# Reordering a step of grouped attention: the whole query projection ahead of the values, the maxima's transpose behind the key piece

## The chip, the cores and the metric

The kernel runs on one core of one Trainium2 chip. The metric is the device time of one execution in microseconds (us). The trace names the engines PE (TensorE, matmuls), PEld (TensorE's weight loads), DVE (VectorE), ACT (ScalarE), POOL (GpSimd) and SP (SyncE, which issues most DMAs).

## The reference

Gated cross attention with a mixture of low-rank experts behind it, for 8 batches of 256 positions with 1024 channels, in float32. There are 32 query heads of 32 channels, and 8 key and value heads, so four query heads share one key head.

```python
def block(x, ctx, ...):
    x = x + tanh(g_xattn) * attention(layernorm(x), ctx, ctx)
    x = x + tanh(g_ffn) * experts(layernorm(x))

def attention(query, key, value):
    Q, K, V = query @ Wq + bq, key @ Wk + bk, value @ Wv + bv   # 32, 8 and 8 heads of 32
    w = softmax(Q K^T / sqrt(32))                               # per query head, 256 x 256
    return (w V) @ Wo + bo
```

The experts' part (a 1024 x 1024 product, a top-2 gate over 8 experts of rank 16) comes behind the attention of all batches. The change doesn't touch it.

## The kernel before

**Precision.** Each float32 operand of the large products is split into a high part (hi, rounded) and a low part (lo, what is left). A product is three matmuls: hi by hi, hi by lo, lo by hi.

**Order of the work.** The attention part runs over batches `b`, and in each over eight steps `s`, one for each key head (a *unit* is one key head of one batch with its four query heads). The last batch has an order of its own. Each step works on several units at once:

- *Scores* of the unit after (`scores(*n1, f)`, four fills f of a bank `sc`, two matmuls each). VectorE reduces each fill to maxima (`score_max`). Fill f needs the maxima of fill f - 2, as there are two banks.
- *Maxima.* VectorE splits them (`maxima`: the cast at L1220 and the subtraction at L1222), TensorE transposes them into bank `sc[0]` (`maxima_t`), ScalarE copies them out (`maxima_out`) and sends them by two DMAs into two rows of `Qstack` (`maxima_in`), so that the next product subtracts them.
- *Transposed scores* of the unit itself (`scores_t`, four fills of the banks `tb`). ScalarE takes their exponentials (`exps`), GpSimd adds the two chunks of keys (`add_chunks`, once for each pair of fills, L544).
- *Values* of the unit before (`pv`): 16 matmuls with 32 columns against V (L759), then 8 against ones for the row sums (L763), which need both additions. VectorE divides (`y_out`: reciprocal L1228, product L1232), SyncE stores (`store_y`).
- *Queries* for a unit four ahead (`q_proj`, two halves of 12 matmuls, L661). ScalarE takes the high part (`q_hi`), VectorE the low part (`q_lo`), SyncE sends them out and brings them back in another layout (`queries_out`, `queries_in`).
- *Key pieces* of the next batch (`kv_piece`, 12 matmuls, L627 and L631; the eight pieces of a batch go one to a step).

**The next batch's input.** In steps 0 and 1 ScalarE and GpSimd split the next context (`ctx_hi`, `ctx_lo`, L535). VectorE takes the layer norm's statistics of the next x (`ln_stats`, first half in step 1, second in step 2). From them GpSimd computes the factor and the shift (`rstd_of`, `shift_of`), in step 2, ahead of that step's `add_chunks`:

```python
for s in range(NKV):
    if s == 2 and not last:
        rstd_of(b + 1)
        shift_of(b + 1)
    add_chunks(b, s, 0)
    add_chunks(b, s, 1)
```

ScalarE applies both in step 3 (`x_apply`); TensorE transposes the result in step 4 (`x_transpose`, four fills, 4 transposes each, in place of a projection), and `x_hi` and `x_lo` split it. Step 5 projects three halves.

**What sets the order.** Each engine runs its own list in the order written, and engines wait for each other by semaphores. [...] The functions that hold the order are the `batch` functions of the five engines.

Of the kernel before, what the change touches and what calls it, by code (L numbers as in the profile page):

```python
# [53 lines left out]
X_FILLS = 4  # L54
# [3 lines left out]
AHEAD = 4  # L58
XT_STEP = NKV - AHEAD
# [24 lines left out]
def build(nc, x, ctxT, wq, wkv, wo, fwT, lbT, bq, bk, bv, bo, bb, gx, gf, out):  # L84
    ctx_ = ExitStack()
    with ctx_:
# [234 lines left out]
        def _(sp):  # L321
# [106 lines left out]
            def batch(b, first, last):  # L428
                for s in range(NKV):
                    u1 = unit_before(b, s, 1, first)  # L430
                    if last and s == 0:
                        load_wo(0)
                    if not (first and s == 0) and s <= XT_STEP:
                        sp.wait_ge(st_full, E_FILLS * unit(b, s))
                        sp.sem_inc(slots_read, 1)
                    if s <= XT_STEP:
                        queries_in(b, s + AHEAD - 1)
                    elif s >= XT_STEP + 2 and not last:
                        sp.wait_ge(st_full, E_FILLS * unit(b, s))
                        sp.sem_inc(slots_read, 1)  # L440
                        if s == XT_STEP + 2:
                            queries_in(b + 1, 0)
                        queries_in(b + 1, s - XT_STEP - 1)
                    if s == (0 if last else 1):
                        keys_in(b, 1)
                    if s == 4 and not last:
                        keys_in(b + 1, 0)
                    if s == 0 and not last:
                        sp.wait_ge(ctx_used, b + 1)
                        load_ctx(b + 1, 0)  # L450
                        sp.wait_ge(pj_full, pj_x(b, X_FILLS - 1) + 1)
                        load_x(b + 1, 0)
                    if s == 1 and not last:
                        sp.wait_ge(kv_full, KV_FILLS * (b + 1))
                        load_ctx(b + 1, 1)
                        load_x(b + 1, 1)
                    if last and s == 0:
                        load_wo(1)
                        sp.wait_ge(kv_free, KV_FILLS * (B - 1) + 2)
                        for n in range(2):  # L460
                            sp.wait_ge(y_st[n], DMA * NKV // 2)
                        for c in range(TC):
                            load_y(0, c)
                    if last and s == 2:
                        load_wo(2)
                    if last and s == 4:
                        load_wo(3)
                    if u1:
                        store_y(*u1)
                    for q in q_made(b, s, last):  # L470
                        queries_out(*q)
                    if s == 3 and not last:
                        keys_out(b + 1, 0)
                    if s == 6 and not last:
                        keys_out(b + 1, 1)
                    if last and s >= XT_STEP:
                        first_loads(s)
# [132 lines left out]
        def _(pe):  # L610
# [210 lines left out]
            def batch(b, first, last):  # L821
                for s in range(NKV):
                    u1 = unit_before(b, s, 1, first)
                    n1 = unit_after(b, s, last)
                    if n1:
                        scores(*n1, 0, last or first and s == 0)
                        scores(*n1, 1)
                    if s < XT_STEP:
                        q_proj(b, s + AHEAD, 0)
                    elif last:  # L830
                        first_o(2 * (s - XT_STEP))
                    elif s == XT_STEP:
                        x_transpose(b + 1, 0)
                        x_transpose(b + 1, 1)
                    elif s == XT_STEP + 1:
                        q_proj(b + 1, 0, 1)
                        q_proj(b + 1, 1, 0)
                    else:
                        q_proj(b + 1, s - XT_STEP, 0)
                    if n1:  # L840
                        scores(*n1, 2)
                        scores(*n1, 3)
                    if s == XT_STEP and not last:
                        kv_piece(b + 1, s - 1)
                        x_transpose(b + 1, 2)
                        x_transpose(b + 1, 3)
                    if u1:
                        pv(*u1)
                    if last:
                        scores_t(b, s, 0)  # L850
                        scores_t(b, s, 1)
                        if n1:
                            maxima_t(*n1)
                        if s < XT_STEP:
                            q_proj(b, s + AHEAD, 1)
                        else:
                            first_o(2 * (s - XT_STEP) + 1)
                        if s == 0:
                            kv_piece(b, KV_PIECES - 1)
                        scores_t(b, s, 2)  # L860
                        scores_t(b, s, 3)
                        continue
                    if s < XT_STEP:
                        q_proj(b, s + AHEAD, 1)
                    elif s > XT_STEP:
                        q_proj(b + 1, s - XT_STEP, 1)
                    maxima_t(*n1)
                    scores_t(b, s, 0)
                    scores_t(b, s, 1)
                    if s == 0:  # L870
# [2 lines left out]
                        q_proj(b + 1, 0, 0)  # L873
                    else:
                        kv_piece(b + 1, s - 1)
                    scores_t(b, s, 2)
                    scores_t(b, s, 3)

# [82 lines left out]
        def _(act):  # L961
# [116 lines left out]
            def batch(b, first, last):  # L1078
                for s in range(NKV):
# [21 lines left out]
                    for q in q_made(b, s, last):  # L1101
                        q_hi(*q)
                    if not last:
                        maxima_out(*n1)
                        exps(b, s, 0)
                        exps(b, s, 1)
                        maxima_in(*n1)
                    exps(b, s, 2)
                    exps(b, s, 3)
                    if s < 2 and not last:  # L1110
                        ctx_hi(b + 1, s)

# [44 lines left out]
        def _(dve):  # L1157
# [136 lines left out]
            def batch(b, first, last):  # L1294
                for s in range(NKV):
# [5 lines left out]
                        score_max(*n1, 0)  # L1301
                        score_max(*n1, 1)
                    if s == XT_STEP and not last:
                        x_lo(b + 1, 0)
                        x_lo(b + 1, 1)
                    if n1:
                        score_max(*n1, 2)
                        score_max(*n1, 3)
                        maxima(*n1)
                    if s in (3, 5) and not last:  # L1310
                        k_lo(b + 1, (s - 3) // 2)
                    if s == XT_STEP and not last:
                        x_lo(b + 1, 2)
                        x_lo(b + 1, 3)
                    if s == 2 and not last:
                        ln_stats(b + 1, 1)
                    if last and s == NKV - 1:
                        for n in WO_ROWS[s]:
                            wo_lo(n)
                    if u1:  # L1320
                        y_out(*u1)
                    if s == 1 and not last:
                        ln_stats(b + 1, 0)
                    if last and s < NKV - 1:
                        for n in WO_ROWS[s]:
                            wo_lo(n)
# [1 line left out]
                        y_lo(0, YLO_STEPS.index(s))  # L1328
                    if last and s == NKV - 1:
                        x_plus_bias(0, 0)  # L1330
                    for q in q_made(b, s, last):
                        q_lo(*q)

            all_batches(dve, batch)

# [174 lines left out]
```

## Time and profile before

| | us |
|---|---|
| median of three runs | 991.14 (990.59 to 992.78) |
| the profiled execution | 990.58 |
| its span, first to last instruction | 988.8 |
| TensorE busy | 962.8 (97%) |
| VectorE busy | 656.8 (66%) |
| ScalarE busy | 302.9 (31%) |
| GpSimd busy | 244.4 (25%) |

The attention part of the seven batches in question runs from about 44 to 505 us. A matmul's time in the trace includes its way through a pipeline, so its rows overlap; the chain of work that ended last gives them without overlap. "Idle before" in a row is the time in which its engine did nothing, with what ended it.

### The profile page before, as it was taken

To read this page: it belongs to the slowest core of one execution; us is meant where nothing else is said; L and a number is where in the kernel's file an instruction comes from. 1 tells how busy PE (TensorE), PEld (TensorE's weight loads), DVE (VectorE), ACT (ScalarE), POOL (GpSimd) and SP (SyncE) were. 2 spreads that over 40 slices of the span, in tenths; PEclk is the share of its full clock that TensorE was granted. 3 is DMA by queue.
4 is the path that set the end of the run, shared out by engine and by line. 5 is a ranking of instruction groups with operands and counts; after the bars stand their busy time and mean duration, and the time that the engine had idled before them with its cause. 6 is when DMAs were issued, how large, how long until landed. Compare 5 with 4: busy or idle time off the path is not lost.

```text
span 988.8 us, 19535 instructions
## 1 busy us (share of the span) xinstructions
PE 962.8 (97%) x7056; PEld 843.9 (85%) x7056; DVE 656.8 (66%) x1203; ACT 302.9 (31%) x563; POOL 244.4 (25%) x234
## 2 busy tenths in 40 slices
PE   7899999999999999999998999999999999999997
PEld 7788888888888888888886588999999999999997
DVE  6487786877877878879778996454455455544543
ACT  5354353453543534434445551011100111100100
POOL 3352442533524435335333340000000000000000
PEclk9999999999999999999999999999999999999999
DMA  9753643635545436355376741111111111111111
GB/s 299 233 158 118 183 152 112 194 96 173 158 123 178 153 107 197 96 160 170 114 202 182 248 159 65 64 64 64 64 64 64 48 50 50 55 51 64 64 43 43
DMA packets 97408, 120.70 MB, mean 122 GB/s; under 512 B 9312, under 2 KB 80096, under 8 KB 96864
## 3 DMA queue, kind: packets, MB, share of 16 engines
q1 hardware_dynamic: 92528, 117.50, 37.6%
q10 hardware_dynamic: 4848, 2.76, 1.0%
q8 instruction: 21, 0.34, 0.1%
q14 instruction: 11, 0.09, 0.0%
HBM read 81.96 MB, written 37.75 MB: 121 GB/s over the span
## 4 chain that ended last, share of the span: by engine, by line
PE 82%; DVE 10%; DMA 3%; issue 2%; POOL 1%; ACT 1%; SPq 1%; ACTq 0%; DVEq 0%; POOLq 0%
PE sc L777 16%; PE pj L661 15%; PE pj L908 13%; PE kvb L908 6%; PE sc L728 6%; PE pvb L759 6%; PE tb L746 5%; PE kvb L631 4%; PE kvb L627 3%; PE pvb L763 2%; DVE rsum L1228 2%; DVE negmax L1208 2%; PE pj L944 2%; DMA Wkv_raw<-wkv 1%; DVE W_lo L1236 1%
## 5 line engine op out<-in xcount | busy, mean ns | idle before, releaser
L544 POOL TENSOR_TENSOR psum_k<-probT 128x512 f32<-128x512 f32 x128 | 166.8, 1304 | 308.8 <-ACT probT L990 308.8
L1208 DVE TENSOR_REDUCE negmax<-sc 128x2 f32<-128x512 f32 x256 | 164.7, 685 | 87.6 <-PE sc L728 87.4
L661 PE MATMUL pj<-xnT,W_hi 128*128 128x256 f32 x960 | 180.8, 287 | 0.0
L661 PEld LDWEIGHTS pj<-xnT,W_hi 128*128 128x128 f32 x960 | 147.1, 188 | 21.0 <-issue 19.8
L990 ACT ACTIVATE probT<-tb 128x512 f32<-128x512 f32 x256 | 137.4, 587 | 66.5 <-PE tb L746 66.3
L777 PE MATMUL sc<-W_hi,yhl 128*128 128x512 f32 x480 | 154.6, 398 | 0.0
L661 PE MATMUL pj<-xnT,W_lo 128*128 128x256 f32 x480 | 134.5, 280 | 0.0
L908 PE MATMUL pj<-Wb_hi,x2T 128*128 128x386 f32 x512 | 134.0, 342 | 0.0
L1228 DVE RECIPROCAL rsum<-pvb 128x256 f32<-128x256 f32 x64 | 111.9, 1749 | 2.7 <-PE pvb L763 2.6
L777 PEld LDWEIGHTS sc<-W_hi,yhl 128*128 128x128 f32 x480 | 90.0, 188 | 21.7 <-issue 0.4
L728 PE MATMUL sc<-Kstack,Qstack 96*128 96x256 f32 x512 | 89.6, 292 | 8.1 <-DMA Kstack<-k_scratch 4.5
L777 PE MATMUL sc<-W_lo,yhl 128*128 128x512 f32 x240 | 94.8, 395 | 0.0
L908 PEld LDWEIGHTS pj<-Wb_hi,x2T 128*128 128x128 f32 x512 | 93.2, 188 | 0.5
L728 PEld LDWEIGHTS sc<-Kstack,Qstack 96*128 96x128 f32 x512 | 76.2, 191 | 20.3 <-DVE negmax L1208 8.4
L590 POOL TENSOR_TENSOR veps<-mv,eps 128x1 f32<-128x1 f32 x16 | 5.3, 328 | 352.6 <-DVE mv L1349 352.6
L981 ACT ACTIVATE Qhl<-pj,bq_sb 128x256 fp32r<-128x256 f32 x64 | 30.4, 475 | 202.0 <-PE pj L661 197.4
L661 PEld LDWEIGHTS pj<-xnT,W_lo 128*128 128x128 f32 x480 | 90.5, 189 | 0.0
L746 PE MATMUL tb<-Qstack,Kstack 98*128 98x512 f32 x256 | 85.8, 416 | 1.2 <-DMA Qstack<-mT 1.2
L908 PE MATMUL pj<-Wb_lo,x2T 128*128 128x386 f32 x256 | 84.2, 338 | 0.0
L908 PE MATMUL kvb<-Wb_hi,x2T 128*128 128x388 f32 x256 | 67.8, 340 | 1.9 <-DVE x2T L1368 1.6
L759 PE MATMUL pvb<-probT,V 128*32 128x256 f32 x1024 | 69.4, 389 | 0.0
L1267 DVE TENSOR_TENSOR x<-x,bias 128x1024 f32<-128x1024 f32 x16 | 19.6, 1224 | 65.2 <-DMA x<-x 65.2
(146 smaller groups left out, 1527.4 us busy)
## 6 DMA issues: line engine op xcount, KB each, us to landing
Qstack<-q_scratch SPq DMA_DIRECT2D x192, 128.0 KB, 2.6
q_scratch<-Qhl SPq DMA_DIRECT2D x64, 256.0 KB, 2.3
xb<-x SPq DMA_DIRECT2D x16, 512.0 KB, 5.7
ctxb_raw<-ctxT SPq DMA_DIRECT2D x16, 512.0 KB, 5.0
yT_scratch<-y_sb SPq DMA_DIRECT2D x64, 128.0 KB, 1.8
yraw<-yT_scratch SPq DMA_DIRECT2D x16, 512.0 KB, 5.0
x<-x SPq DMA_DIRECT2D x16, 512.0 KB, 3.4
out<-x SPq DMA_DIRECT2D x16, 512.0 KB, 2.6
```

Source lines behind the costliest of these rows:

```text
L544: nc.gpsimd.tensor_tensor(psum_k[:, g, :], probT[:, s % 2, 0, g, :], probT[:, s % 2, 1, g, :], ALU.add).then_inc(pk_ok, 1)
L631: last = nc.tensor.matmul(kvb[:, c * KV:(c + 1) * KV], ctxb[x_][:, k, c * P:(c + 1) * P], Wkv[w][:, k, KV:2 * KV], **flags)
L661: last = nc.tensor.matmul(pj[m % 2][:, 0:T], W1[w][:, k, m * P:(m + 1) * P], xnT[:, h, k, :], start=k == 0 and w == HI and h == HI, stop=k ...
L728: last = nc.tensor.matmul(sc[f % 2][:, i * T:(i + 1) * T], Qstack[0:ROWS, s % AHEAD, 2 * pair + i, qc * P:(qc + 1) * P], Kstack[0:ROWS, s, ...
L746: nc.tensor.matmul(tb[f % 2][:], Kstack[0:ROWS_M, s, kc * P:(kc + 1) * P], Qstack[0:ROWS_M, s % AHEAD, 2 * pair:2 * pair + 2, :].rearrange ...
L759: nc.tensor.matmul(pvb[DH * g:DH * (g + 1), 0:T], V[:, kc, s * DH:(s + 1) * DH], probT[:, s % 2, kc, g, :], start=kc == 0, stop=kc == TC - 1)
L777: last = nc.tensor.matmul(sc[h][:], yhl[:, c, y_, k, :], W1[w][:, k, h * 512:(h + 1) * 512], start=k == 0 and y_ == HI and w == HI, stop=k ...
L908: last = nc.tensor.matmul(f_bank[g][:, 0:F_AT[g + 1] - F_AT[g]], x2T[:, a, k, :], Wb[w][:, k, F_AT[g]:F_AT[g + 1]], start=k == 0 and (a, w ...
L981: nc.scalar.activation(Qhl[:, m % AHEAD, HI, :], pj[m % 2][:, 0:T], ACT.Identity, bias=bq_sb[:, m:m + 1]).then_inc(qhi_ok, 1)
L990: nc.scalar.activation(probT[:, s % 2, kc, 2 * pair:2 * pair + 2, :].rearrange("p g t -> p (g t)"), tb[f % 2][:], ACT.Exp, scale=SCALE).th ...
L1208: nc.vector.tensor_reduce(negmax[:, s % 2, qc, 2 * pair:2 * pair + 2], sc[f % 2][:].rearrange("p (g k) -> p g k", g=2), axis=AX.X, op=ALU.max,
L1228: nc.vector.reciprocal(rsum[:], pvb[:, T:2 * T]).then_inc(rs_ok, 1)
```

## The change

In every batch but the last a step has a new order on four engines. GpSimd's list stays as it is.

- TensorE, before: score fills 1, 2; first half of a query; fills 3, 4; values; second half; maxima's transpose; transposed scores 1, 2; key piece; transposed scores 3, 4. After: fills 1, 2; both halves; values; fills 3, 4; transposed scores 1, 2; key piece; maxima's transpose; transposed scores 3, 4. In step 4 all x transposes and their key piece stand ahead of the values. The first score fill now always waits for the copy of the maxima's transpose (`mt_ok`).
- ScalarE: `maxima_out` stands behind the first two `exps`, `maxima_in` behind all four.
- VectorE: `q_lo` and `k_lo` stand ahead of the third and fourth maxima, the second half of `ln_stats` behind `y_out`, all four `x_lo` together.
- SyncE: `store_y` stands behind `queries_out`.

```diff
 # SyncE
-                    if u1:
+                    if u1 and last:
                         store_y(*u1)
                     for q in q_made(b, s, last):
                         queries_out(*q)
+                    if u1 and not last:
+                        store_y(*u1)
...
 # TensorE
                     if n1:
-                        scores(*n1, 0, last or first and s == 0)
+                        scores(*n1, 0, True)
                         scores(*n1, 1)
...
                     if s < XT_STEP:
+                        q_proj(b, s + AHEAD, 0)
                         q_proj(b, s + AHEAD, 1)
-                    elif s > XT_STEP:
+                    elif s == XT_STEP:
+                        x_transpose(b + 1, 0)
+                        x_transpose(b + 1, 1)
+                        kv_piece(b + 1, s - 1)
+                        x_transpose(b + 1, 2)
+                        x_transpose(b + 1, 3)
+                    elif s == XT_STEP + 1:
+                        q_proj(b + 1, 0, 1)
+                        q_proj(b + 1, 1, 0)
+                        q_proj(b + 1, 1, 1)
+                    else:
+                        q_proj(b + 1, s - XT_STEP, 0)
                         q_proj(b + 1, s - XT_STEP, 1)
-                    maxima_t(*n1)
+                    if u1:
+                        pv(*u1)
+                    scores(*n1, 2)
+                    scores(*n1, 3)
                     scores_t(b, s, 0)
                     scores_t(b, s, 1)
                     if s == 0:
                         kv_piece(b, KV_PIECES - 1)
...
                     else:
                         kv_piece(b + 1, s - 1)
+                    maxima_t(*n1)
                     scores_t(b, s, 2)
                     scores_t(b, s, 3)
...
 # ScalarE
                     if not last:
-                        maxima_out(*n1)
                         exps(b, s, 0)
                         exps(b, s, 1)
-                        maxima_in(*n1)
+                        maxima_out(*n1)
                     exps(b, s, 2)
                     exps(b, s, 3)
+                    if not last:
+                        maxima_in(*n1)
...
 # VectorE
                     if s == XT_STEP and not last:
-                        x_lo(b + 1, 0)
-                        x_lo(b + 1, 1)
+                        for f in range(X_FILLS):
+                            x_lo(b + 1, f)
+                    if not last:
+                        if s in (3, 5):
+                            k_lo(b + 1, (s - 3) // 2)
+                        for q in q_made(b, s, last):
+                            q_lo(*q)
                     if n1:
                         score_max(*n1, 2)
                         score_max(*n1, 3)
                         maxima(*n1)
-                    if s in (3, 5) and not last:
-                        k_lo(b + 1, (s - 3) // 2)
-                    if s == XT_STEP and not last:
-                        x_lo(b + 1, 2)
-                        x_lo(b + 1, 3)
-                    if s == 2 and not last:
-                        ln_stats(b + 1, 1)
...
                     if u1:
                         y_out(*u1)
-                    if s == 1 and not last:
-                        ln_stats(b + 1, 0)
+                    if s in (1, 2) and not last:
+                        ln_stats(b + 1, s - 1)
...
-                    for q in q_made(b, s, last):
-                        q_lo(*q)
+                    if last:
+                        for q in q_made(b, s, last):
+                            q_lo(*q)
```

## Rows read from the trace of the kernel before

**Rows 1.** The page's first part: busy us, share of the span, instructions.

```profile
PE 962.8 (97%) x7056; PEld 843.9 (85%) x7056; DVE 656.8 (66%) x1203; ACT 302.9 (31%) x563; POOL 244.4 (25%) x234
```

**Rows 2.** The chain (start us, us, what), projections of step 5, batches 0 and 6.

```profile
83.29 2.84 PE pj L661 x24
...
480.75 2.84 PE pj L661 x24
```

**Rows 3.** The chain, step 7 of batch 3 and the next step's start.

```profile
298.02 0.48 PE sc L728 x4
298.50 1.42 PE pj L661 x12
...
300.40 1.00 PE pvb L759 x16
...
301.83 1.61 PE pj L661 x12
303.44 0.11 PE sc L736
...
304.01 1.44 PE kvb L631 x12
...
305.92 0.52 PE sc L728 x4
```

**Rows 4.** The chain, steps 3 and 4 of batch 4.

```profile
332.50 0.50 PE sc L728 x2
...
334.00 0.43 PE pvb L763 x8
...
339.01 0.88 PE pj L647 x8
...
344.40 0.21 PE sc L736
```

**Rows 5.** VectorE by time: start us, us, line; batch 3 step 7, batch 4 steps 2, 4.

```profile
300.20 1.29 DVE L1208 TENSOR_REDUCE negmax<-sc 128x2 f32<-128x512 f32 x2 [0.60 <-PE sc L728]
301.61 0.17 DVE L1220 CAST mx<-negmax 128x8 fp32r<-128x8 f32 x1
...
301.90 1.75 DVE L1228 RECIPROCAL rsum<-pvb 128x256 f32<-128x256 f32 x1
...
304.10 0.48 DVE L1176 SCALAR_TENSOR_TENSOR Qhl<-pj,bq_sb,Qhl 128x256 fp32r<-128x256 f32 x1
...
325.24 1.75 DVE L1220 CAST mx<-negmax 128x8 fp32r<-128x8 f32 x1
...
327.11 1.28 DVE L1188 BATCH_NORM_STATS2 bnst<-xb 128x6 f32<-128x512 f32 x2
...
340.11 1.29 DVE L1200 TENSOR_TENSOR xnT<-pj,xnT 128x512 fp32r<-128x512 f32 x2
```

**Rows 6.** GpSimd by time, batch 4, steps 2 and 3.

```profile
324.58 2.39 POOL L535 TENSOR_TENSOR ctxb_lo<-ctxb_raw,ctxb_hi 128x1024 fp32r<-128x1024 f32 x1 [0.58 <-ACT ctxb_hi L1021]
...
330.17 2.54 POOL L544 TENSOR_TENSOR psum_k<-probT 128x512 f32<-128x512 f32 x2
```

**Rows 7.** ScalarE by time, batches 3, 4 and the last; ACTq is its queue.

```profile
305.72 1.09 ACT L990 ACTIVATE probT<-tb 128x512 f32<-128x512 f32 x2 [0.67 <-PE tb L746]
...
344.64 0.27 ACT L999 ACTIVATE mT<-sc 16x128 f32<-16x128 f32 x1 [0.99 <-PE sc L736]
...
510.96 1.29 ACTq L1006 DMA_DIRECT2D Qstack<-mT  x2
```

**Rows 8.** Weight loads by time, the first of the step at 305.92.

```profile
305.70 0.53 PEld L728 LDWEIGHTS sc<-Kstack,Qstack 96*128 96x128 f32 x4 [0.21 <-issue]
```

**Rows 9.** TensorE by time, two waits of the last batch (idle before, releaser).

```profile
518.34 0.73 PE L746 MATMUL tb<-Qstack,Kstack 98*128 98x512 f32 x2 [1.20 <-DMA Qstack<-mT]
...
540.34 1.89 PE L794 MATMUL pj<-W_hi,yhl 128*128 128x512 f32 x6 [2.61 <-DVE yhl L1236]
```

**Rows 10.** Busy time by window: length, engines, granted clock, DMA share, GB/s.

```profile
541.00:545.00 4.00, 4.00 (x29) 2.53 (x31) 2.06 (x5) 0.30 (x1) 0.00 (x0) 0.57 0.58 190
```

More of the change, by code:

```diff
@@ L825, in batch @@
                     if n1:
-                        scores(*n1, 0, last or first and s == 0)
+                        scores(*n1, 0, True)
                         scores(*n1, 1)
[L828 to L842, printed above, removed]
-                    if s == XT_STEP and not last:
[L844 to L848, printed above, removed]
-                    if last:
+                    if last:
+                        if s < XT_STEP:
+                            q_proj(b, s + AHEAD, 0)
+                        else:
+                            first_o(2 * (s - XT_STEP))
+                        if n1:
+                            scores(*n1, 2)
+                            scores(*n1, 3)
+                        if u1:
+                            pv(*u1)
                         scores_t(b, s, 0)
@@ L863, in batch @@
                     if s < XT_STEP:
+                        q_proj(b, s + AHEAD, 0)
                         q_proj(b, s + AHEAD, 1)
-                    elif s > XT_STEP:
+                    elif s == XT_STEP:
[8 more added lines that the diff above has]
+                        q_proj(b + 1, 1, 1)
+                    else:
+                        q_proj(b + 1, s - XT_STEP, 0)
                         q_proj(b + 1, s - XT_STEP, 1)
-                    maxima_t(*n1)
+                    if u1:
+                        pv(*u1)
+                    scores(*n1, 2)
+                    scores(*n1, 3)
                     scores_t(b, s, 0)
@@ L1309, in batch @@
                         maxima(*n1)
-                    if s in (3, 5) and not last:
-                        k_lo(b + 1, (s - 3) // 2)
-                    if s == XT_STEP and not last:
-                        x_lo(b + 1, 2)
-                        x_lo(b + 1, 3)
-                    if s == 2 and not last:
-                        ln_stats(b + 1, 1)
                     if last and s == NKV - 1:
```

## The prediction

> **What bounds the kernel now.** I read the busy table first: TensorE is busy 97% of the span [rows 1]. That share hides small waits, so the second view is the chain that ended last, in order of time. In the attention part (all batches but the last) it is nearly one unbroken line of TensorE work. One step of a batch reads there [rows 3]: four score matmuls 0.48, half a query projection 1.42, the other two score fills 0.48, values and row sums 1.43, the other half 1.61 (the first weights after the 32-column matmuls come 0.19 late), maxima's transpose 0.11, two transposed scores 0.46, key piece 1.44, two transposed scores 0.47. Sum 7.89 us. The reader should see that this engine sets the step, and that a reordering can win only what the chain shows as waits.
>
> Those are few. Step 4 has two pairs of x transposes (0.87 each) for one half projection and its transpose after the values takes 0.21 [rows 4]: 8.14. Step 5 has three half projections: 9.31. A batch without waits is 6 x 7.89 + 8.14 + 9.31 = 64.79. From step 5 of batch 0 to step 5 of batch 6 the chain takes 397.46 us, 66.24 a batch [rows 2]. So 1.45 us a batch are waits, about 10.2 over the seven batches that change: the most that can be won, 1%.
>
> The third view, VectorE by time, says where they come from. In step 2 the cast of the maxima takes 1.75 instead of 0.17 [rows 5]: it ends at 326.99, and GpSimd's context subtraction, begun at 324.58, at 326.97 [rows 6]. Everything behind the cast is late, and in step 3 a pair of score matmuls takes 0.50 instead of 0.24 because its weights waited for a maximum [rows 4].
>
> **The change, part by part.** No engine gets more or less work; only orders differ. I write f for the start of the third score fill, which is 0.48 + 1.42 = 1.90 into a step now, and 0.48 + 2.84 + 1.43 + 0.20 = 4.95 after the change. (The late weights after the values now hit the scores; I keep 0.2.) VectorE answers f so [rows 3, 5]: reduce at f + 0.28, cast f + 1.69, reciprocal f + 1.98, the next instruction 2.20 after that, f + 4.18.
>
> *What it removes.* The whole query is projected before the values, q_lo runs in the gap ahead of the third reduce, and the cast comes 6.6 us into a step. The context subtraction of steps 0 and 1 follows the second addition: the last exps end at f + 2.5 + 0.27 + 1.09 [rows 7], the addition 1.3 and the subtraction 2.4 later, near f + 7.6, or 4.6 into the next step [rows 6]. So the late cast and the waits behind it go. I credit all: -10.2. The queries' store on SyncE stands ahead of store_y, which now holds that queue until about 1.2 us into the next step. Queued behind it are queries_in, keys_in, keys_out and the context and x loads. They go out where they do now or up to half a microsecond later, for uses at least a step away: nothing.
>
> *What it adds, A: the additions of step 2.* GpSimd's order is not changed: at step 2 it computes rstd and shift of the next batch before it adds that step's probabilities, and rstd waits for the statistics of VectorE. Before, these stood ahead of y_out. Now they stand behind it. They begin at f + 4.18 = 9.13 into step 2. In the trace the two additions end 5.60 after the statistics begin (327.11 to 330.17 + 2.54) [rows 5, 6], so at 14.73, which is 6.84 into step 3. The row sums of that unit, which need both additions, come up at 0.48 + 2.84 + 1.00 = 4.32. TensorE waits 2.5 us, and nothing covers it, because scores 3, 4 and all else of the step are queued behind the values. Before, the sums started at 334.00 and the additions had ended at 332.71 [rows 4, 6]: covered by 1.3. Seven batches: +17.6. What is late next: x_apply, then q_hi and q_lo of step 3 can begin when the shift is there, 3.06 after the statistics began, 4.3 into step 3 [rows 5, 6]. They have until the late third reduce, 4.95 + 2.5 + 0.28 = 7.7. I take these 3.4 us as enough; it is the tightest spot behind the stall.
>
> *B: step 4.* y_out ends at f + 4.18 and a step ends at f + 2.97 (0.48 + 0.47 + 1.44 + 0.11 + 0.47), so VectorE enters step 4 1.2 us late, makes two maxima (1.29) and two x_lo (1.29) [rows 5]. The third transpose needs the first x_lo, at 3.15; TensorE arrives at 0.48 + 0.87 + 1.44 = 2.79. With the fourth behind the second x_lo (3.8) it loses 0.6. The late weights cost 0.2 there instead of 0.1 at the small transpose [rows 3, 4]. 0.7 x 7: +4.9.
>
> *C: the wait for the maxima's copy.* The first score fill of each step now waits until ScalarE has copied the transposed maxima, and the transpose stands only two transposed scores ahead. The copy begins 0.03 after the transpose ends and takes 0.27 [rows 4, 7]; so the weights of the score fill can begin 0.34 after it. Today they begin 0.22 ahead of their matmuls [rows 3, 8], which is 0.25 after the same point. The delay is 0.09. If an unhidden weight load costs 0.26, as the pair of 0.50 says [rows 4], it is 0.13. Bounds: nothing, where the load is quick enough to catch up, to 0.2. I take 0.1 on 56 steps, +5.6. It also moves the turns of A and B 0.1 later, 14 times: -1.4.
>
> *D: the maxima's DMAs.* They are issued behind exps 3, 4, half a step later, and hold ScalarE's queue 1.29 [rows 7]; behind them stand ctx_hi, k_hi and q_hi, none due within that time. Four microseconds are left until the transposed scores. Once, beside loads of several MB, such a DMA landed about 6 us after its issue and TensorE lost 1.2 [rows 7, 9]. Nothing taken, 2 us as the upper bound at the last batch.
>
> *E: TensorE's clock.* After a gap of 2.61 the granted clock was 0.57 over the next 541 to 545 us, near the lower of the two levels, 1.2 against 2.4 GHz [rows 9, 10]. That costs 4 x 0.43 = 1.7. My stall of 2.5 is just shorter. Between nothing and 7 x 1.7, I take three falls, and 0.5 of each is given back because a slower end of step 3 covers most of B: +3.6. The Trainium skill, "TensorE: Matmul & The Clock Gate", section "What's actually happening", says that the throttled state is the default and that activity releases it; this trace agrees with its 0.57.
>
> Sum: -10.2 + 17.6 + 4.9 + 5.6 - 1.4 + 3.6 = +20.1 on the profiled execution's 990.58 (its span is 988.8; the median of the runs is 991.14, half a microsecond more). That gives 1010.7: **1011 us**.
>
> **The rivals.**
>
> *The clock falls at every stall.* The nearest row fell. Then E is +8.4 with the give-back, +11.9 without: 1015 to 1019.
>
> *No clock fall, and C is hidden.* The stall is shorter than the gap that fell, and the weights catch up: 990.58 - 10.2 + 17.6 + 4.9 = 1003; with C as taken, 1007.
>
> *The other side: the additions are not late.* If the second addition ended by 4.32 into step 3, so 2.5 us sooner than I place it, A and E would vanish: 990.58 - 10.2 + 4.9 = 985 without C, 990 with it. Faster is decided there. For it speaks that today the same chain has 1.3 us to spare [rows 4, 6]. Against it: the statistics stand behind a reciprocal and a product of 2.20 in VectorE's order, and f is 3.05 later.
>
> *The cast meets the additions.* The exps of the first two transposed scores end at f + 0.48 + 0.27 + 1.09 = f + 1.84 [rows 3, 7], and the addition starts behind them; the cast starts at f + 1.69 at the latest seen. If VectorE is late by 0.2 or more, the cast may stand behind an addition of 1.27 [rows 6], as it stands behind the subtraction today. The slack up to the transpose is 0.4, so a step loses 0.9, 49 steps 44: 1050. VectorE should be idle ahead of f in every step but step 3, so I give it little. The Trainium skill, "SBUF — State Buffer", section "Who interferes with whom", states the rule: a cast of VectorE and a GpSimd instruction share a port pair, whichever is first holds it for its whole instruction, and the other blocks. The trace agrees (326.99 against 326.97). By it a late cast loses about 1.2; by the row of the free cast, 0.17, it loses nothing.
>
> **How the numbers follow.** Forecast 0.41, clock at every stall 0.20, no fall or hidden copy 0.26, additions not late 0.10, cast against additions 0.03. Changes below 0.2%, 2 us, are about what a measurement of this kernel can't tell from none. The case of the additions splits into faster 0.07 (without C) and same 0.03 (with it). All others are slower: 0.90. For 8 in 10 I leave out the additions' case and the collision, and reach from below 1003 to above 1019: 1001 to 1021.
>
> **What would show it.** Right: TensorE waits on psum_k once a batch, ahead of L763 in step 3, about 2.4 each; no cast over 0.3 in steps 1 and 2; x transposes of step 4 waiting on x_lo, 0.3 to 0.6; first score fills 0.1 later behind the transposed scores; pieces of clock 0.5 after some of the stalls. Wrong: no wait at the sums (A fails, and with it the sign), casts of 1 us in ordinary steps, or a step without waits that is not 7.9 to 8.0, so that the new neighbours on TensorE cost what I didn't see.

## The result and the profile after

| | median us | runs | ratio to before, 95% interval |
|---|---|---|---|
| before | 991.17 | 6 (990.59 to 992.78) | |
| after | 1025.93 | 6 (1020.84 to 1026.32) | 1.0342 [1.0321, 1.0363] |

The change makes the kernel 3.4% slower: 34.8 us where I had forecast 20, and the time lies 5 us above my range. The profiled execution took 1025.71 (span 1023.9). Line numbers of the kernel after are up to 8 higher.

The busy table [rows 1] again says little; first the page's row, then the projections of step 5 on the chain (start us, us, what) in batches 0 and 6 [rows 2]:

```profile
PE 980.3 (96%) x7056; PEld 842.8 (82%) x7056; DVE 640.8 (63%) x1203; ACT 314.7 (31%) x563; POOL 244.4 (24%) x234
```

```profile
89.88 4.26 PE pj L663 x36
512.40 4.26 PE pj L663 x36
```

Against 83.29 and 480.75 the first is 6.6 later and the second 31.7; the span ends 35.1 later. So 6.6 us are lost up to step 5 of batch 0, 25.0 over the next six batches (70.42 each instead of 66.24), and 3.5 behind that. An ordinary step on the chain, the one at 310.38:

```profile
310.38 0.69 PE sc L730 x4
311.07 2.84 PE pj L663 x24
313.92 1.00 PE pvb L761 x16
314.92 0.43 PE pvb L765 x8
315.35 0.67 PE sc L730 x4
316.02 0.47 PE tb L748 x2
316.49 1.43 PE kvb L633 x12
317.92 0.11 PE sc L738
318.03 0.47 PE tb L748 x2
```

It is 8.12 us, against 7.89 [rows 3]. The late weights behind the values fall on the second scores (0.67), as forecast. What the forecast had too small is the first line: 0.69 for the two first score fills instead of 0.48, in every step.

The second view is what TensorE waited for (engine, line, releaser: us in total, times, longest), over the whole span:

```profile
PE pvb L765 <- POOL psum_k L546: 8.8, 7, 2.1
PE kvb L629 <- POOL ctxb_lo L537: 6.9, 6, 2.3
PE tb L748 <- DMA Qstack<-mT: 4.0, 5, 1.2
PE sc L730 <- DMA Qstack<-q_scratch: 2.2, 1, 2.2
```

The row sums wait for the additions, as forecast, but 2.1 us only in batch 0; in five later batches it is 1.1 to 1.4, not 2.4, and in one nothing (the seventh wait, 0.8, is in the last batch). The other three I had at nothing; before, TensorE waits for such things 0.5, 1.2 and 0 us. The new one is the key piece of step 2, which waits for the context subtraction. Where that comes from is read backwards through three engines in batch 4, from SyncE's issues (start us, us, line, transfer); step 1 starts at 334.73:

```profile
330.56 0.36 SPq L325 DMA_DIRECT2D ctxb_raw<-ctxT  x1
331.11 0.36 SPq L335 DMA_DIRECT2D xb<-x  x1
331.58 0.36 SPq L364 DMA_DIRECT2D q_scratch<-Qhl  x1
336.17 0.36 SPq L375 DMA_DIRECT2D yT_scratch<-y_sb  x1
338.27 1.27 SPq L370 DMA_DIRECT2D Qstack<-q_scratch  x3
339.80 1.25 SPq L358 DMA_DIRECT2D Kstack<-k_scratch  x3
341.30 0.36 SPq L325 DMA_DIRECT2D ctxb_raw<-ctxT  x1
```

The query's store (L364) now goes directly behind two loads of 512 KB each, and the queue's next load of queries (L370) waits for it to land. In the kernel before store_y stood between them, and the wait for it put the query's store 3.8 us behind the second load (312.79 after 308.96). The DMA view (transfer, count, KB, us from issue to landing) from 330 to 340 us, and under it the same row of the kernel before from 312 to 320 us:

```profile
q_scratch<-Qhl SPq DMA_DIRECT2D x1, 256.0 KB, 6.7
```

```profile
q_scratch<-Qhl SPq DMA_DIRECT2D x1, 256.0 KB, 2.6
```

So the second context load goes 6.6 us into step 1 where it went 4.6 in, ScalarE converts it at 346.40 and GpSimd subtracts it until 349.90. TensorE's key piece of step 2 waits for that (third line), and in step 3 its row sums wait for the additions (fourth):

```profile
346.40 1.06 ACT L1027 ACTIVATE ctxb_hi<-ctxb_raw 128x1024 fp32r<-128x1024 f32 x1 [2.67 <-DMA ctxb_raw<-ctxT]
```

```profile
347.53 2.37 POOL L537 TENSOR_TENSOR ctxb_lo<-ctxb_raw,ctxb_hi 128x1024 fp32r<-128x1024 f32 x1 [2.44 <-ACT ctxb_hi L1027]
```

```profile
349.95 0.39 PE L629 MATMUL kvb<-ctxb_hi,Wkv_hi 128*128 128x256 f32 x1 [0.95 <-POOL ctxb_lo L537]
...
357.87 0.64 PE L765 MATMUL pvb<-psum_k,ones 128*32 128x256 f32 x8 [1.11 <-POOL psum_k L546]
```

The Trainium skill, "DMA: Bandwidth & Descriptors", section "Queues, rings and completion order", says that each DMA engine consumes the descriptors of one issuer in ring order. This trace agrees: 6.7 us directly behind 1 MB, 2.6 where 3.8 us had passed since the same two loads.

The granted clock (windows: length, busy us of PE, PEld, DVE, ACT and POOL, clock, DMA share, GB/s) behind the waits of 2.07 and 2.28 us, and behind those of 0.95 and 1.11:

```profile
76.00:80.00 4.00, 4.00 (x20) 3.74 (x19) 3.59 (x6) 1.09 (x2) 1.27 (x1) 0.57 0.17 66
...
280.00:286.00 6.00, 5.75 (x33) 5.40 (x34) 5.52 (x12) 2.17 (x5) 1.83 (x6) 0.72 0.53 164
```

```profile
349.00:353.00 4.00, 3.05 (x23) 2.65 (x23) 3.83 (x7) 2.10 (x5) 0.90 (x1) 1.00 0.50 164
357.00:362.00 5.00, 4.13 (x32) 3.23 (x33) 3.44 (x6) 2.97 (x7) 2.10 (x2) 1.00 0.14 52
```

These are the two falls within the seven batches, and each costs 4 x 0.43 or 6 x 0.28 = 1.7 us.

### The profile page after: what moved, and what is told of

Same layout as the page of the kernel before. It is cut to its first block, busy times and chain, and to the rows that moved or that the text cites. A ratio compares the mean times of both kernels' runs of the same rounds, so it can differ in the third digit from the quotient of the medians.

```text
span 1023.9 us, 19585 instructions
## 1 busy us (share of the span) xinstructions
PE 980.3 (96%) x7056; PEld 842.8 (82%) x7056; DVE 640.8 (63%) x1203; ACT 314.7 (31%) x563; POOL 244.4 (24%) x234
## 4 chain that ended last, share of the span: by engine, by line
PE 75%; DVE 9%; DMA 7%; issue 4%; POOL 2%; SPq 2%; ACT 1%; DVEq 0%; ACTq 0%; POOLq 0%
PE sc L779 16%; PE pj L914 13%; PE pj L663 12%; PE kvb L914 7%; PE sc L730 6%; PE pvb L761 4%; PE kvb L633 4%; PE tb L748 4%; DVE rsum L1235 3%; DVE negmax L1215 2%; PE pvb L765 2%; DMA q_scratch<-Qhl 2%; PE pj L950 2%; POOL psum_k L546 1%; PE tb L899 1%
## 5 line engine op out<-in xcount | busy, mean ns | idle before, releaser
L663 PE MATMUL pj<-xnT,W_hi 128*128 128x256 f32 x960 | 173.9, 282 | 0.0
L730 PEld LDWEIGHTS sc<-Kstack,Qstack 96*128 96x128 f32 x512 | 70.9, 192 | 55.0 <-issue 49.7
L730 PE MATMUL sc<-Kstack,Qstack 96*128 96x256 f32 x512 | 94.3, 306 | 8.2 <-DMA Kstack<-k_scratch 4.9
L1183 DVE SCALAR_TENSOR_TENSOR Qhl<-pj,bq_sb,Qhl 128x256 fp32r<-128x256 f32 x64 | 30.9, 483 | 98.0 <-ACT Qhl L987 98.0
L748 PE MATMUL tb<-Qstack,Kstack 98*128 98x512 f32 x256 | 88.3, 426 | 4.1 <-DMA Qstack<-mT 4.0
L1274 DVE TENSOR_TENSOR x<-x,bias 128x1024 f32<-128x1024 f32 x16 | 20.3, 1267 | 62.7 <-DMA x<-x 62.7
```

Source lines behind the costliest of these rows:

```text
L663: last = nc.tensor.matmul(pj[m % 2][:, 0:T], W1[w][:, k, m * P:(m + 1) * P], xnT[:, h, k, :], start=k == 0 and w == HI and h == HI, stop=k ...
L730: last = nc.tensor.matmul(sc[f % 2][:, i * T:(i + 1) * T], Qstack[0:ROWS, s % AHEAD, 2 * pair + i, qc * P:(qc + 1) * P], Kstack[0:ROWS, s, ...
L748: nc.tensor.matmul(tb[f % 2][:], Kstack[0:ROWS_M, s, kc * P:(kc + 1) * P], Qstack[0:ROWS_M, s % AHEAD, 2 * pair:2 * pair + 2, :].rearrange ...
L1183: nc.vector.scalar_tensor_tensor(Qhl[:, m % AHEAD, LO, :], pj[m % 2][:, 0:T], bq_sb[:, m:m + 1], Qhl[:, m % AHEAD, HI, :].bitcast(F32), op ...
```

## The experiments

Three suspects came out of the profile: **the statistics** behind y_out (the additions late), **the copy** (the first score fill waits for it), and **the context load** held up on SyncE. The first four kernels each undo a part of the change; all started from the kernel after, and the median of before in the same session was 993.9.

**e1_store**, SyncE's store_y ahead of queries_out again:

```diff
-                    if u1 and last:
+                    if u1:
                         store_y(*u1)
...
-                    if u1 and not last:
-                        store_y(*u1)
```

> The changed kernel with one part undone: on SyncE store_y stands ahead of queries_out again, as before the change. Theory 1 (the queries' write went out right behind 1 MB of context and x loads, landed late, held the queue ahead of the second context load, and so made the key piece of step 2 wait for ctx_lo): the waits of the key piece on ctx_lo, 6.9 us in the changed kernel, go to nearly nothing. Since they lie in the same stretch as the wait of the row sums for the additions (1.1 each), that wait grows towards the 2.4 of the forecast, so the time falls by only 3 to 8 us, to about 1018 to 1023. Rival (the late context is its own cost, the sums keep their 1.1): the time falls by 9 or more, to 1016 or below. Rival (the context load is late for another reason): no change, the waits on ctx_lo stay.

Measured 1031.94, ratio 1.0391 [1.0366, 1.0417]: slower than after, which none of my three readings had. TensorE's wait on ctxb_lo grew from 6.9 to 11.1. The old order doesn't help, because store_y itself is late now: y_out ends 1.3 us into the next step, and everything queued behind it goes later, the second context load 7.7 us into its step instead of 6.6.

**e2_stats**, the statistics of half 1 ahead of y_out in step 2 again:

```diff
+                    if s == 2 and not last:
+                        ln_stats(b + 1, 1)
                     if u1:
                         y_out(*u1)
-                    if s in (1, 2) and not last:
-                        ln_stats(b + 1, s - 1)
+                    if s == 1 and not last:
+                        ln_stats(b + 1, 0)
```

> The changed kernel with one part undone: the second half of the next batch's statistics stands ahead of y_out in step 2 again. Theory (step A of the forecast: GpSimd's additions of step 2 are late because the statistics stand behind the reciprocal): TensorE's waits on psum_k, 8.8 us in the changed kernel, go to zero; the waits on ctx_lo and on the maxima's DMAs stay; time down by 8 to 11 us, to 1015 to 1018. Rival (the additions are late because step 2 as a whole is late): the waits on psum_k stay above 0.5 each, time down by less than 3.

Measured 1014.61, ratio 1.0218 [1.0171, 1.0265]. The waits at the row sums go from 8.8 to 0.5, those on ctxb_lo stay (5.9). That fits, and shows that the additions are late for the reason I gave.

**e3_bank**, the maxima transposed into the second score bank, so that the second score fill waits for their copy instead of the first:

```diff
-                if f == 0 and mt_wait:
+                if f == 1 and not (isinstance(b, int) and b == 0 and s == 0):
                     pe.wait_ge(mt_ok, unit(b, s))
...
-                nc.tensor.transpose(sc[0][0:2 * TC * G, 0:P], mx[:, s % 2].rearrange("p h c -> p (h c)").bitcast(F32),
+                nc.tensor.transpose(sc[1][0:2 * TC * G, 0:P], mx[:, s % 2].rearrange("p h c -> p (h c)").bitcast(F32),
```

> The changed kernel, but the maxima are transposed into the second score bank instead of the first, so that the second score fill of the next step waits for their copy and not the first: 0.24 us later in TensorE's order. Theory (step C of the forecast: the 0.69 us of the first four score matmuls, 0.48 before, is the wait for the copy plus a weight load that is not hidden): these four take 0.48 again, an ordinary step 7.9 instead of 8.11, and 56 steps bring 10 to 12 us, so 1014 to 1016. Rival (the 0.21 comes from the new neighbours on TensorE, two transposed scores behind a 16-column transpose): the step stays at 8.11, no change in time.

Measured 1022.94, ratio 1.0308 [1.0267, 1.0349]. The first fills are back at 0.48, but the time is only 3 us lower and not 10, and the interval overlaps that of the kernel after: the wait on ctxb_lo grew to 11.9. A TensorE that is faster in the ordinary steps only reaches the late context sooner.

**e4_three**, the three edits together:

> The three edits together: SyncE's order of before, the statistics ahead of y_out, the maxima in the second bank. If the three costs are all there is beside the x transposes of step 4 (0.6 each), nothing waits in steps 1 to 3, a batch takes 65.5, and the time is 982 to 988, below the kernel before (991). If the order has another cost that only shows when these are gone (the cast against GpSimd, the maxima's DMAs), it stays at 990 to 1000.

Measured 1024.56, ratio 1.0311 [1.0287, 1.0334], where I had 982 to 988: the plainest miss. With two costs undone the third took everything. In its trace, SyncE's issue of the second context load (step 1 starts at 328.6), ScalarE's conversion, TensorE's key piece and the clock behind it:

```profile
336.36 0.36 SPq L325 DMA_DIRECT2D ctxb_raw<-ctxT  x1
```

```profile
342.56 1.06 ACT L1025 ACTIVATE ctxb_hi<-ctxb_raw 128x1024 fp32r<-128x1024 f32 x1 [4.79 <-DMA ctxb_raw<-ctxT]
```

```profile
346.10 0.58 PE L627 MATMUL kvb<-ctxb_hi,Wkv_hi 128*128 128x256 f32 x1 [2.20 <-POOL ctxb_lo L535]
```

```profile
346.00:350.00 4.00, 3.90 (x16) 3.65 (x17) 3.75 (x9) 0.56 (x2) 2.02 (x6) 0.50 0.30 91
```

The load goes 7.8 into the step, and TensorE's waits on ctxb_lo sum to 14.5. So store_y ahead had made the load later still; the queue had to be tested in another way.

The next four issue that load early (median of before in their session: 991.9): **e5_ctx** alone, **e6_ctx_stats** with the edit of e2, **e8_ctx_bank** with that of e3, **e7_ctx_stats_bank** with both.

```diff
                     if s == 1 and not last:
-                        sp.wait_ge(kv_full, KV_FILLS * (b + 1))
-                        load_ctx(b + 1, 1)
                         load_x(b + 1, 1)
...
                         queries_out(*q)
+                    if s == 0 and not last:
+                        sp.wait_ge(kv_full, KV_FILLS * (b + 1))
+                        load_ctx(b + 1, 1)
```

> SyncE alone is changed against the kernel after: the context load of half 1 of the next batch is issued at the end of step 0, behind queries_out and ahead of store_y, instead of in step 1 behind queries_in. Theory (the late second context load sets the end of step 2): GpSimd's wait behind it goes, so TensorE's wait on ctxb_lo ahead of the key piece goes from 2.3 each to under 0.5, and its wait on psum_k at the row sums of step 3 grows from 1.1 to about 2.4, because that stall is no longer shared. Time 1016 to 1024 (faster than after by 2 to 10 us). Rival (the load is early enough, the context subtraction is late because GpSimd's order makes it late): waits on ctxb_lo stay at 1 to 2.3 in most batches, time within 2 us of after's 1026.

> As e5_ctx, and VectorE makes the statistics of half 1 ahead of y_out in step 2 again. Theory (late context load and late statistics are the two stalls of a batch): no wait of TensorE over 0.7 is left in an ordinary batch, a batch takes 64.8 + 1.7 (first score fills 0.2 later) + 0.7 (step 4) = 67.2, time 1000 (996 to 1004). Rival (something else moves up behind every stall removed): a new wait on PE of 1 us or more in each batch, time 1010 to 1015 as with the statistics alone (1014.6).

> As e6_ctx_stats, and the maxima are transposed into the second score bank, so that the second score fill waits for their copy and not the first. Theory (wait for the copy in every step is 0.2): steps of 7.9, batch 65.5, time 984 to 992: level with the kernel before or a little faster. Rival (the 0.2 a step was slack for the DMAs of the maxima or the context and comes back as a wait there): steps of 7.9 but waits on DMAs at the transposed scores or the key piece, time 995 to 1005.

> As e5_ctx, with the maxima in the second score bank, the statistics still behind y_out. Theory (three costs that add: late load, late statistics 2.4 a batch, copy 0.2 a step): 10 us under e5_ctx, 1007 to 1014, with the wait on psum_k at the row sums of step 3 in every batch, 2.2 to 2.6 each, and some clock falls. Rival (the costs overlap also here): within 4 us of e5_ctx.

| statistics behind y_out | copy awaited by | load as in after | load early |
|---|---|---|---|
| yes | first fill | after 1.0342 | e5 1.0343 [1.0317, 1.0369], 1026.26 |
| yes | second fill | e3 1.0308 | e8 1.0255 [1.0238, 1.0272], 1017.45 |
| no | first fill | e2 1.0218 | e6 1.0138 [1.0119, 1.0158], 1005.65 |
| no | second fill | | e7 1.0044 [1.0024, 1.0063], 996.01 |

In the right column the costs add: the copy's wait is 0.0088 or 0.0094 of the time, 8.7 to 9.3 us, the statistics 0.0205 or 0.0211, 20.3 to 20.9. e8 is 8.8 under e5, a little less than the 10 expected, and e6 has 67.39 a batch for 67.2. But all four times lie above the ranges I gave, by 2 us (e5, e6) to 4 (e7). The load is worth 0.0080 (8 us) where the statistics are back in place, and nothing in the kernel after, which I had not expected. There the two stalls of a batch share one price: with the load early the waits on ctxb_lo are gone, as expected, and the row sums wait longer by as much. TensorE's wait at the row sums in e5, and the clock behind one of them:

```profile
PE pvb L766 <- POOL psum_k L547: 15.8, 8, 2.3
```

```profile
287.00:292.00 5.00, 4.89 (x28) 4.25 (x29) 3.88 (x7) 1.47 (x4) 1.33 (x2) 0.66 0.14 52
```

15.8 us is about what the kernel after waits at both places, 8.8 + 6.9. The additions end at a time that VectorE's order in step 2 sets, ahead of the key piece; a stall of 1 us there takes 1 us from the stall of 2.2 behind, and in batch 3, where the key piece waits 2.28, the row sums wait for nothing. And two short stalls leave the clock up, where the whole one of 2.2 lowered it in five batches of seven.

In e6 and e7 the chain's projections of step 5, batches 0 and 6, are

```profile
86.56 4.26 PE pj L664 x36
490.87 4.25 PE pj L664 x36
```

```profile
85.78 4.26 PE pj L664 x36
483.38 4.26 PE pj L664 x36
```

so 67.39 and 66.27 a batch, the second level with before's 66.24. The time of e7 is that of its rival (a wait on DMAs, 995 to 1005), but the place is another: in the seven batches TensorE waits for no DMA from step 0 of the first one on, and they are level with before. What is lost, 5.0 us of the span, lies up to step 5 of batch 0 (85.78 against 83.29) and in the last batch (span 993.8, 2.4 more behind the second marker), where the scores do wait for a query's DMA:

```profile
533.26 0.75 PE L731 MATMUL sc<-Kstack,Qstack 96*128 96x256 f32 x4 [2.40 <-DMA Qstack<-q_scratch]
```

In the session of the last four the median of before was 992.74. **e11_last** is e7 with queries_out ahead of store_y in the last batch too:

```diff
-                    if u1 and last:
-                        store_y(*u1)
                     for q in q_made(b, s, last):
                         queries_out(*q)
...
-                    if u1 and not last:
+                    if u1:
                         store_y(*u1)
```

> As e7_ctx_stats_bank, with queries_out ahead of store_y in the last batch too. Theory (the last batch is 2.4 us longer than before because a query's store stands behind the late store_y and the scores wait 2.4 for it): that wait goes, time 993 to 994.5. Rival (the wait only moves to the weights or the row sums): 995.5 to 997.

Measured 994.61, ratio 1.0022 [1.0006, 1.0038]. The query's store goes 37.7 us behind the second marker instead of 42.0 (before: 38.9), the scores' wait on q_scratch falls from 2.4 to 0.4 us, and the time behind the second marker (482.81 there, span 991.0) is 508.2, level with before's 508.1; the intervals of e7 and e11 overlap, so it is the trace that shows it.

**e10_before_maxima** is the kernel before with one part of the change: maxima's transpose behind the key piece, its copy and DMAs behind the exps, the first fill waiting for the copy.

```diff
-                        scores(*n1, 0, last or first and s == 0)
+                        scores(*n1, 0, True)
...
-                    maxima_t(*n1)
                     scores_t(b, s, 0)
                     scores_t(b, s, 1)
...
                         kv_piece(b + 1, s - 1)
+                    maxima_t(*n1)
```

> The kernel before with one part of the change: maxima's transpose behind the key piece, its copy and DMAs behind the exps as in the change, and the first score fill of each step waiting for the copy. Theory (the wait costs 0.2 a step wherever it is): steps of 8.1 instead of 7.89, time 999 to 1004, with waits of the transposed scores on the maxima's DMAs if the half step they lost is needed. Rival (slack elsewhere takes it up): 991 to 995.

Measured 1003.47, ratio 1.0110 [1.0083, 1.0137]: 10.9 us from this part alone, as the theory had it. Not all of that is the copy: the part moves the maxima's DMAs too, and TensorE's waits on them are 3.6 us against 1.2. On its chain the first and the second pair of score fills of a step, and the next step's first:

```profile
228.59 0.69 PE sc L728 x4
...
230.70 0.48 PE sc L728 x4
...
236.71 0.69 PE sc L728 x4
```

**e9_before_early** is the kernel before in its own order, with only the second context half sooner: its load as in e5, ScalarE's conversion ahead of q_hi, GpSimd's subtraction ahead of the additions of step 1.

```diff
+                    if s == 1 and not last:
+                        ctx_lo(b + 1, 1)
                     add_chunks(b, s, 0)
                     add_chunks(b, s, 1)
-                    if s < 2 and not last:
-                        ctx_lo(b + 1, s)
+                    if s == 0 and not last:
+                        ctx_lo(b + 1, 0)
```

> The kernel before, in its own order on TensorE and VectorE. Only the second half of the next batch's context comes sooner: its load goes in step 0 behind queries_out, ScalarE converts it ahead of q_hi of step 1, and GpSimd subtracts it ahead of that step's additions instead of behind them. Theory (the 1.45 us of waits a batch in the kernel before come from that subtraction meeting the cast of step 2): the cast of step 2 takes 0.17 and the pair of score matmuls behind it 0.24, time 980 to 984, 7 to 10 us under the kernel before; so what the change credits itself with is to be had without its reordering. Rival (the waits are in VectorE's own load, or the load lands too late and moves the conversion into q_hi's time): 989 to 995.

Measured 989.69, ratio 0.9963 [0.9949, 0.9977], faster than both kernels, but by 3 us and not 7 to 10, so within the range of the rival. The cast of step 2, 1.75 before [rows 5], and the markers of batches 0 and 6:

```profile
324.06 0.17 DVE L1225 CAST mx<-negmax 128x8 fp32r<-128x8 f32 x1
```

```profile
83.59 2.84 PE pj L664 x24
475.93 2.84 PE pj L664 x24
```

65.39 a batch instead of 66.24: of the 1.45 us of waits, 0.85 go with the meeting of cast and subtraction. The cast of step 1, which meets the first half's subtraction, stays at 1.13 as before, and costs the chain nothing there (in batch 4 that step takes 7.89 in the kernel before and 7.90 here).

**e12_before_wait** is the kernel before with GpSimd waiting for the cast:

```diff
                     if s < 2 and not last:
+                        if s == 1:
+                            pool.wait_ge(mxhi_ok, unit(b, 3) + 1)
                         ctx_lo(b + 1, s)
```

> The kernel before with one wait more: GpSimd's subtraction of the second context half waits until the cast of step 2 has ended. Theory (the same collision): the cast takes 0.17, the key piece of step 2 then waits 0.2 to 0.5 for the subtraction; time 982 to 987. Rival (moving the collision only swaps waits): 989 to 993.

Measured 990.57, ratio 0.9978 [0.9965, 0.9991]: a smaller gain, again in the range of the rival, since the key piece now waits for the subtraction in each of the seven batches, 2.1 us in all. Between them, the two runs bear out the rule of the Trainium skill weighed in the prediction ("SBUF — State Buffer", "Who interferes with whom"): in both the cast of step 2 falls from 1.75 to 0.17 when the subtraction is not running.

## Why the prediction was wrong

The sign was right, the size not. Two steps failed: SyncE's order, put at nothing, and the removed waits, credited in full. One term was mis-sized: C, the wait for the copy, taken at 0.1 us a step where the trace shows 0.21. By the steps, in us of the whole kernel:

| step | forecast | measured | from |
|---|---|---|---|
| A and E, additions late, clock | +21.2 | +20.3 to 20.9 | e5 to e6, e8 to e7 |
| C, the copy | +4.2 net | +8.7 to 9.3; 10.9 together with D | e6 to e7, e5 to e8, e10 |
| all else: removed waits, B, D, SyncE | -5.3 | +4.4 | e7 against before |
| the load behind store_y and the query's store | 0 | 0 in the kernel after, +8 without A | after to e5, e2 to e6 |
| sum | +20.1 | +33.4 to 34.6 | after: +33.9 by its ratio |

**A** held. With the load early the row sums wait 2.1 to 2.5 in each of the seven batches (2.5 forecast), and undoing it gives 21 us. In the kernel after it shows as 1.1 at the row sums and 1.0 at the key piece, which the forecast did not have: that the late context load adds nothing there is luck, since it falls into a stall that A costs anyway.

**E** held in size: two falls in the batches there, one of them behind a wait of the key piece, five of seven in e5, three taken. No run separates the 0.5 given back.

**C** is the term that was mis-sized: 0.21 to 0.23 a step, just above the upper bound of 0.2, not 0.1. On 56 steps 0.21 is 11.8; the runs give less, as part comes back elsewhere (in e7 the row sums wait 0.2 to 0.3 in each of the seven batches, in e6 not at all). The trace has the copy on ScalarE and the weight load behind it

```profile
318.07 0.27 ACT L1005 ACTIVATE mT<-sc 16x128 f32<-16x128 f32 x1 [0.69 <-PE sc L738]
```

```profile
318.45 0.53 PEld L730 LDWEIGHTS sc<-Kstack,Qstack 96*128 96x128 f32 x4 [0.39 <-issue]
```

The load begins 0.11 behind the copy's end, where I had let it follow at 0.04: so 0.42 behind the transpose, against the 0.25 that I read as the time of before. That alone is 0.17 and not 0.09, and nothing hides the load then, since TensorE has no other matmul ahead of the fill. I had its unhidden price, 0.26, in my rows and reckoned only 0.13 from it.

**The removed waits** (-10.2, "I credit all") and **SyncE's order** ("They go out where they do now or up to half a microsecond later ... nothing") are the steps that failed outright. Together with B and D they were to give -5.3; e7, which has neither the late statistics nor the copy ahead of the first fill nor the late load, loses 4.4. Three places account for it, on the profiled span 10.3 in all (5.0 over before instead of 5.3 under). The batches of e7 are level with before (66.27) where 64.79 + 0.7 was due: 0.78 x 6 = 4.7. The late cast is gone, as forecast (0.17 in steps 1 and 2 of its batch 4), but new waits take its place: step 3 there takes 8.37 instead of 7.89, since the sums still wait 0.26 for the additions, with the statistics back in their old place, and load their weights 0.21 late. And the cast was not worth all of the 1.45 to begin with (0.85 in e9). In the last batch the scores wait 2.4 for a query whose store stands behind store_y (e11). And up to step 5 of batch 0 it loses 2.5 where 0.7 was to be won; of that, 0.9 is lost ahead of step 0, under a clock that is lower for longer than in before's trace (granted 0.69 against 0.84 from 33 to 44 us). e9, in before's order, has 0.69 there as well and comes to step 0 0.6 late, so most of this is not shown to be the change's. Another 1.0 is lost in step 0, by the cast below. What failed in the SyncE step is the count of what is queued: I asked how late store_y makes those behind it, and not what the moved store meets in front of it, which is 1 MB of loads. That is not all of it: in e1 the store stands behind store_y again and lands 2.8 us after its issue, yet the context load goes later still. In either order that load is 2 us or more later in its step than before, where I had half a microsecond at most.

**B** held: step 4 takes 8.88, so 0.74 over 8.14 where 0.7 was forecast (0.21 of it is C's), and 8.89 in e7, where C's is gone and the third and fourth x transposes wait 0.29 for x_lo. **D** was taken at nothing with 2 as the bound; the waits on these DMAs are 4.0 us in five places against 1.2 in one, so 2.8 more, a little over the bound. The rival in which **the cast meets the additions** came true once: in step 0 of batch 0 the third score fill is answered late, behind q_lo, the cast starts 0.4 behind GpSimd's addition and ends with it, and the maxima's transpose waits 1.09:

```profile
49.89 1.27 POOL L546 TENSOR_TENSOR psum_k<-probT 128x512 f32<-128x512 f32 x1 [10.85 <-ACT probT L996]
50.29 0.90 DVE L1227 CAST mx<-negmax 128x8 fp32r<-128x8 f32 x1
51.45 0.28 PE L738 MATMUL sc<-ident,mx 128*16 128x128 f32 x1 [1.09 <-DVE mx L1229]
```

In all later steps of the seven batches the cast takes 0.17, except in step 2, where the late context subtraction makes it 0.33 to 0.36 in five of them.

Open is how the 2.8 us of D hang on the moved issue: e6, with the same issue order, has 1.1 and e10 3.6. Open is also why three of e7's batches take 66.2 to 66.7 us where the others take 66.1. And of the 1.45 us a batch, what remains in e9 (0.6) was found only in step 4 (8.45 instead of 8.14, the scores behind x_lo), where it is 0.3.

## What to carry to other kernels

When a transfer is moved in a queue, ask on both sides: what it now holds up, and what large transfers it now stands behind, because the next wait in that queue is for its landing. In this kernel a wait put in front of a matmul cost more than the data was late (0.21 where the load could begin 0.17 later), as the weight load behind it was no longer hidden; the nearest row in which that happened (0.26) was the better price. Two stalls of one batch don't add where the second is due at a fixed time, so undoing one can win nothing (e5: 0, with the other undone 8 us), and single undoings have to be read in pairs.

## What the hardware showed that was not expected

A 256 KB store to memory landed after 6.7 us when it was issued directly behind two 512 KB loads of the same queue, after 2.6 us when 3.8 us had passed since them. Whether the order of the queue or the shared transfer rate delays it, no run separates. The clock fell behind waits of TensorE shorter than the 2.61 of [rows 9]: in the first seven batches of after, e5 and e8 sixteen waits of 2.06 to 2.49 stand alone, and behind twelve of them the granted clock of the next 4 us is 0.50 to 0.72, so it is at the lower of its two levels (1.2 against 2.4 GHz) for more than half of them; behind four it stays 1.00, as behind all ten waits on GpSimd of 0.58 to 1.54 in the kernel after.
